# Step order of a two-layer attention and expert kernel planned with tabled priorities, and GpSimd's pauses between row transfers left out

## What was changed

The order of steps is planned in another way, and the durations in the plan are new. Each step gets a number `when` from a table `WHEN` (2,059 numbers, in tenths of a microsecond, cut below), and the plan takes the part with the smallest `at + 0.03 * when`, where `at` is when it can start. So a part whose `when` is 100 us lower is taken first even if it can start up to 3 us later, with the engine idle until then. In the plan alone, a third indirect transfer in a row on GpSimd starts no sooner than 1.0 us after the end of the one before. In the program itself the `pow` after every second `send` is left out, and `s.pause` is read nowhere. The steps, their instructions and their sizes stay as they were.

```diff
 DMA = 16
 
-PAUSE = 1
 
 ROW = DIM + 1
 RETURNED = 2 * GT * P
+WHEN = {
+    "load_rest": (
...
+    "mark": (
+        6149, 4262, 5925, 6702, 8897, 8246, 3461, 9248,),
+    "send": (
+        7901, 7941, 7985, 8040, 8082, 8130, 8040, 8098, 8139, 8188, 8232, 8258, 8205, 8256, 8299, 8337, 8384, 8415, 9554, 9617, 9644,
...
+    "take_back": (
+        4598, 6806, 4908, 5717, 11645, 11285, 11313, 11402,),
+    "add": (
+        10563, 10685, 13786, 13907, 10613, 10734, 13416, 10852, 13462, 12340, 12386, 10974, 9288, 9333, 8189, 8234,),
+    "store": (
+        13889, 15282, 12697, 14853, 10155, 15884, 12610, 13663,),
+}
+
...
+    when: float = 0.0
+    pause: bool = False
...
 
 PARTS = {
-    "load_rest": (("sp", 0.47),), "load_x": (("sp", 0.65),), "fill": (("sp", 0.6),), "load_expert": (("sp", 0.5),),
-    "stats": (("dve", 1.75), ("pool", 1.8)), "norm": (("act", 1.5),), "turn": (("pe", 0.55), ("act", 0.52)),
...
-    "m_park": (("sp", 0.5),), "m_load": (("sp", 1.0),),
-    "score": (("pe", 0.27), ("act", 0.95), ("pool", 0.65)), "values": (("pe", 1.2), ("act", 0.52)),
...
-    "second": (("pe", 0.9), ("act", 0.3), ("sp", 0.5)), "combine": (("pool", 1.0), ("dve", 0.35)), "store": (("sp", 0.5),),
...
-PARTS_MAX = ((("pe", 0.45), ("dve", 1.15)), (("pe", 0.34), ("dve", 1.15)), (("pe", 0.25), ("dve", 0.88)), (("pe", 0.3), ("dve", 1.15)))
+    "load_rest": (("sp", 0.47),), "load_x": (("sp", 0.5),), "fill": (("sp", 0.52),), "load_expert": (("sp", 0.55),),
+    "stats": (("dve", 1.2), ("pool", 1.68)), "norm": (("act", 1.54),), "turn": (("pe", 0.55), ("act", 0.48)),
...
+    "m_park": (("sp", 0.36),), "m_load": (("sp", 1.5),),
+    "score": (("pe", 0.25), ("act", 0.91), ("pool", 0.6)), "values": (("pe", 1.2), ("act", 0.48)),
...
+    "second": (("pe", 0.9), ("act", 0.17), ("sp", 0.5)), "combine": (("pool", 1.26), ("dve", 0.28)), "store": (("sp", 0.45),),
+    "mark": (("dve", 0.1),), "send": (("pool", 1.35),), "take_back": (("sp", 0.95),), "add": (("dve", 1.05),)}
...
+PARTS_MAX = ((("pe", 0.46), ("dve", 1.13)), (("pe", 0.34), ("dve", 1.13)), (("pe", 0.25), ("dve", 0.87)), (("pe", 0.3), ("dve", 1.13)))
...
+INDIRECT = ("scatter", "combine", "send")
+MOST_IN_A_ROW = 2
+PAUSE = 1.0
+URGENCY = 0.03
...
+        for kind, steps in self.by_kind.items():
+            for k, s in enumerate(steps):
+                s.when = WHEN[kind][k] / 10 if kind in WHEN else s.at
...
         left = sum(len(self.parts(s)) for s in self.steps)
+        in_a_row = 0
         while left:
             best = None
             for (engine, kind, x), queue in queues.items():
@@ -656,17 +838,26 @@
                     continue
                 s = queue[k]
                 at = max(ready(s, engine, at_part[id(s)]), free[engine])
-                key = (at, s.at)
+                if kind in INDIRECT and engine == "pool" and in_a_row >= MOST_IN_A_ROW:
+                    at = max(at, free["pool"] + PAUSE)
+                key = (at + URGENCY * s.when, s.when)
                 if at < LATE and (best is None or key < best[0]):
-                    best = (key, (engine, kind, x), s)
-            (at, _), name, s = best
+                    best = (key, (engine, kind, x), s, at)
+            _, name, s, at = best
             engine, k, parts = name[0], at_part[id(s)], self.parts(s)
+            if engine == "pool":
+                late = at - free["pool"]
+                if s.kind in INDIRECT:
+                    s.pause = in_a_row >= MOST_IN_A_ROW and late < 2 * PAUSE
+                    in_a_row = 1 if late >= PAUSE - 1e-6 else in_a_row + 1
+                else:
+                    in_a_row = 0
             heads[name] += 1
             left -= 1
             at_part[id(s)] += 1
             us = parts[k][1]
             free[engine] = at + us
-            s.done[engine] = at + us + (LANDS.get(s.kind, 0.0) if engine == "sp" or (engine == "pool" and s.kind in ("scatter", "combine", "send")) else 0.0)
+            s.done[engine] = at + us + (LANDS.get(s.kind, 0.0) if engine == "sp" or (engine == "pool" and s.kind in INDIRECT) else 0.0)
             self.orders[engine].append(s)
             if k + 1 < len(parts):
...
-            pauses = [0]
-
-            def pause():
-
-                for n in range(PAUSE):
-                    if pauses[0]:
-                        pool.wait_ge(paused, pauses[0])
-                    pool.tensor_tensor(r_small[:, 2, 0:QT], consts[:, C_EPS:C_EPS + QT], consts[:, C_HALF:C_HALF + QT], ALU.pow).then_inc(paused, 1)
-                    pauses[0] += 1
...
             for s in plan.order("pool"):
...
@@ -1259,8 +1440,6 @@
                     pool.wait_ge(read[u.bank], u.after)
                     pool.indirect_dma_start(returned[g][:, :], bass.IndirectOffsetOnAxis(ap=goes_to[g][:, s.x:s.x + 1], axis=0),
                                             kept[slot], None).then_inc(sent_back[slot], DMA)
-                    if s.x % 2:
-                        pause()
```

More of the change, by code:

```diff
@@ L106 @@
 DMA = 16
-PAUSE = 1
 ROW = DIM + 1
 RETURNED = 2 * GT * P
+WHEN = {
+    "load_rest": (
+        -379, -375, -371, -367, -363, -359, -355, -351, -347, -343, -339, -335, -331, -327, -323,),
+    "stats": (
+        1220, 895, 518, 811, 1208, 1135, 1616, 1808, 1681, -2931, 1660, 2214, 2954, 2907, 3081, 2545, 3363, 3385, 3498, 584, 4102, 380,
+        4059, 3926, 5044, 4882, 2572, 3407, 4902, 5806, 5368, 5197, 3314, 5651, 5877, 5533, 6016, 6557, 4995, 7455,),
+    "norm": (
+        5378, 4128, 1111, 1093, 1525, 1487, 2131, 1055, 2031, 1822, 2024, 2297, 2101, 3061, 3101, 4038, 2992, 3454, 3950, 3882, 3806,
+        4375, 4723, 1481, 4448, 4829, 5074, 5026, 5116, 5628, 5056, 4305, 5483, 5448, 5062, 5697, 6804, 6731, 7645, 4691,),
+    "turn": (
+        2190, 197, -595, 1038, 1186, 1311, 1664, 1555, 1919, 1999, 1894, 2457, 2853, 3146, 3662, 3440, 3688, -1125, 3904, 4235, 4756,
+        4569, 5093, 4905, 5384, 5164, 5841, 5523, 6493, 6696, 7092, 6951,),
+    "q0": (
+        -1892, -2265, 723, 951, 1169, 1522, 2191, 2455,),
+    "kv0": (
+        2944, 1500, 760, 1070, 1390, 1852, 2226, 2628,),
+    "mid": (
+        -495, 2892, 3331, -2951, -403, -3670, -2618, -280, 1784, -1655, 369, -1342, -2243, 1750, 3403, 2649, 3135, 3093, 3570, 3996,
+        4242, 3259, 4535, 1828, 5011, 4991, 3149, 5172, 5839, 5670, 4833, 4202,),
+    "park": (
+        1039, -2180, 4103, -53, 1906, 1072, -771, -292, 971, -2622, -300, 279, -380, -73, 4063, 1749, -2045, 1514, -5426, 157, -1449,
+        -2257, -1212, 2953, -1317, 2279, -3365, 2978, -1743, 4542, -1564, -1632,),
+    "stacks": (
+        1721, -3886, 2754, -1517, -806, -1962, 1452, 227, 2020, -3485, 3996, -878, 2574, -1046, 3909, -8215, 2059, -4647, 3876, 1144,
+        4317, 3274, 5753, 2037, 3389, 1968, 4518, 2649, 5583, 57, 4776, 3136,),
+    "max": (
[17 rows of a table added]
+    "load_x": (
+        400, 460, 550, 560, 1004, 1236,),
+    "m_hi": (
+        420, 547, 787, 941, 822, 1029, 1561, 1729, 1868, 2040, 2389, 2605, 2640, 2960, 3078, 3280, 3573, 3830, 4064, 4271, 4511, 4760,
+        5091, 5270, 5311, 5510, 5699, 5833, 5940, 6104, 6457, 6605,),
+    "m_mid": (
+        -154, -28, 835, 989, 1138, 1345, 617, 786, 521, 694, -1774, -1557, 2751, 3071, 3217, 3418, 3506, 3763, 3761, 3968, 4425, 4673,
+        3951, 4131, 5115, 5314, 3714, 3848, 4547, 4711, 6285, 6432,),
+    "m_park": (
+        -5302, -5176, -52, 102, -3517, -3310, -1623, -1454, 261, 433, 2042, 2259, -2454, -2134, 1080, 1281, 2980, 3237, 898, 1105, 1248,
+        1496, 1538, 1718, 2693, 2892, -535, -401, 4584, 4748, 4797, 4945,),
+    "m_load": (
+        718, 845, -1644, -1490, 483, 690, -279, -111, 1946, 2118, 3111, 3327, 65, 385, 3235, 3436, -2561, -2304, -928, -721, -1183, -934,
+        1521, 1701, 3286, 3485, 178, 312, 3592, 3756, -549, -402,),
+    "score": (
[16 rows of a table added]
+    "load_expert": (
+        619, 779, 934, 1094, 1312, 1472, 1661, 1821, 5099, 5179, 5259, 5339, 5533, 5613, 5693, 5773,),
+    "values": (
[7 rows of a table added]
+    "fill": (
+        750, 800, 850, 900, 950, 1000, 3000, 3100, 3200, 3300, 3400, 3500, 3600, 3700, 3800, 3900,),
+    "normalise": (
+        917, 1069, 1290, 1484, 1621, 1822, 1901, 2026, 2373, 2517, 2339, 2609, 2960, 3227, 3757, 3959, 1117, 1379, 4892, 5193, 4949,
+        5142, 5449, 5580, 5715, 5854, 6043, 6291, 6250, 6447, 6830, 6963,),
+    "turn_ctx": (
+        1041, 1424, 1757, 1941, 1964, 3025, 3187, 3517, 4186, 4977, 4900, 4140, 6183, 6299, 6780, 2639,),
+    "project": (
+        1121, 1337, 1810, 2151, 365, 2882, 3527, 3321, 4116, 5010, 5418, 5647, 5759, 6337, 6326, 6979,),
+    "logits": (
+        1302, 1628, 2061, 868, 572, 2404, 3647, 3948, 4786, 5369, 5416, 5647, 6600, 6631, 6892, 7106,),
+    "route": (
+        -523, 3112, 1239, 2689,),
+    "choose": (
+        -2605, 441, 6018, 8340,),
+    "places": (
+        1518, 2920, 5538, 7230,),
+    "scatter": (
[5 rows of a table added]
+    "fetch": (
```

(68 more changed lines are left out.)

## The computation

```python
x = L0_attn_x                                              # (8, 512, 128) f32
x = x + _L0_attn_ref(_layernorm(x), wq, wk, wv, wo)        # 16 query heads, 4 key heads
x = x + _L0_ffn_ref(_layernorm(x), router_w, router_b, w1, w2)   # top-1 expert of 8, silu(a)*g, hidden 512
x = x + _L1_attn_ref(_layernorm(x), W_q, W_dkv, W_uk, W_uv, W_o, ln_gamma, ln_beta)  # keys and values from a latent of 32, rope
x = x + _L1_ffn_ref(_layernorm(x), gate_w, gate_b, w1, b1, w2, b2)     # top-2 experts of 8, relu, hidden 512
# _L1_ffn_ref, cut:
topk_vals, topk_idx = jax.lax.top_k(probs, 2)
h = jax.nn.relu(jnp.einsum('nd,edh->neh', x_flat, w1) + b1)
y = jnp.einsum('neh,eho->neo', h, w2) + b2
out_flat = jnp.einsum('ne,neo->no', dense_gate, y)
```

## The kernel as it stood

| | before |
|---|---|
| median of 3 runs | 1129.2 us (1120.73 to 1133.56) |
| profiled execution, its own time | 1127.09 us |
| its span | 1125.3 us |
| TensorE (PE) busy | 910.3 us, 81% |
| PE weight loads (PEld) busy | 600.8 us, 53% |
| VectorE (DVE) busy | 650.4 us, 58% |
| ScalarE (ACT) busy | 611.6 us, 54% |
| GpSimd (POOL) busy | 558.9 us, 50% |
| granted TensorE clock, mean | 0.897 |
| DMA moved | 142.75 MB |

### One profiled run, no edit

One profiled execution on the slowest core, in us unless ns is written; L12 is line 12 of the kernel. 1 busy time (PEld: TensorE's weight loads), 2 busy tenths in 40 slices (PEclk: granted clock), 3 DMA queues, 4 the chain that ended last, 5 costly groups with the idle time before them and its releaser, 6 DMA issues.

```text
span 1125.3 us, 24941 instructions
## 1 busy us (share of the span) xinstructions
PE 910.3 (81%) x8964; PEld 600.8 (53%) x8964; DVE 650.4 (58%) x1266; ACT 611.6 (54%) x1170; POOL 558.9 (50%) x785
## 2 busy tenths in 40 slices
PE   4788889848998899966998799987599985599861
PEld 2344445415985444433996344543255784498761
DVE  1887988838434787776456767898555150011106
ACT  3187777702454767844534477874368752265431
POOL 3153443460013875565103765657753656628873
PEclk9999999967999888987999769998879996799976
DMA  6446233251763251461662445344311454467646
GB/s 162 114 126 188 63 88 71 71 164 56 239 203 107 75 149 73 89 173 51 222 214 81 79 134 126 78 115 132 89 36 33 129 158 132 125 187 222 177 124 218
DMA packets 136722, 142.75 MB, mean 127 GB/s; under 512 B 35036, under 2 KB 112924, under 8 KB 136444
## 3 DMA queue, kind: packets, MB, share of 16 engines
q1 hardware_dynamic: 130012, 127.61, 41.1%
q0 software_dynamic: 6592, 13.55, 3.7%
HBM read 100.32 MB, written 45.95 MB: 130 GB/s over the span
## 4 chain that ended last, share of the span: by engine, by line
PE 52%; DVE 14%; another core or an unknown queue 8%; ACT 8%; issue 7%; POOL 7%; DMA 3%; SPq 1%; DVEq 0%; ACTq 0%; POOLq 0%
PE psum L1479 12%; PE psum L1411 10%; DVE neg_max L1671 9%; PE psum L1489 8%; PE psum L1393 5%; PE psum L1367 4%; ACT scratch L1601 4%; POOL returned L1260 2%; PE psum L1373 2%; PE psum L1437 2%; POOL scratch L1242 1%; POOL route_small L1188 1%; PE psum L1446 1%; PE psum L1299 1%
## 5 line engine op out<-in xcount | busy, mean ns | idle before, releaser
L1671 DVE TENSOR_REDUCE neg_max<-psum 128x2 f32<-128x768 f32 (+3 forms) x352 | 381.2, 1119 | 112.6 <-PE psum L1373 66.1
L1601 ACT ACTIVATE scratch<-psum 128x1024 f32<-128x1024 f32 x320 | 317.5, 1023 | 115.0 <-PE psum L1393 92.9
L1242 POOL TENSOR_SCALAR_AFFINE_SELECT scratch<-scratch 128x512 f32<-128x512 f32 x256 | 159.5, 638 | 303.7 <-ACT scratch L1601 301.6
L1367 PE MATMUL psum<-k_stack,q_stack 52*128 52x128 bf16 (+3 forms) x1024 | 139.5, 333 | 53.7 <-DVE neg_max L1671 26.2
L1411 PE MATMUL psum<-scratch,values 128*32 128x512 f32 (+3 forms) x2048 | 176.2, 469 | 5.5 <-POOL scratch L1242 4.3
L1479 PE MATMUL psum<-rows_t,w_now 128*128 128x128 f32 x1360 | 179.1, 284 | 1.5 <-issue 0.9
L1489 PE MATMUL psum<-w,hidden_t 128*128 x992 | 142.1, 289 | 36.0 <-DVE w L1668 19.0
L1479 PEld LDWEIGHTS psum<-rows_t,w_now 128*128 128x128 f32 x1360 | 166.7, 198 | 8.2 <-issue 6.0
L1393 PE MATMUL psum<-q_stack,k_stack 55*128 55x512 bf16 (+3 forms) x1024 | 128.4, 324 | 43.4 <-DVE neg_max L1671 16.7
L1489 PEld LDWEIGHTS psum<-w,hidden_t 128*128 128x128 f32 x992 | 127.2, 201 | 46.2 <-issue 45.9
L1637 ACT ACTIVATE hidden_t<-psum,w_now 128x128 f32<-128x128 f32 x312 | 88.3, 370 | 107.5 <-PE psum L1479 65.2
(11 more groups left out here) (124 smaller groups left out, 1001.3 us busy)
## 6 DMA issues: line engine op xcount, KB each, us to landing
w_now<-in_w SPq DMA_DIRECT2D x78, 322.0 KB
w_now<-in_w SPq DMA_DIRECT2D x46, 512.0 KB
q_stack<-q_parts SPq DMA_DIRECT2D x64, 192.0 KB
q_parts<-q_parts SPq DMA_DIRECT2D x16, 384.0 KB, 3.8
k_stack<-k_parts SPq DMA_DIRECT2D x32, 192.0 KB, 3.4
rows_in<-sorted_in SPq DMA_DIRECT2D x18, 258.0 KB
sorted_in<-in_empty_rows SPq DMA_DIRECT2D x8, 516.0 KB
q_parts<-q_parts SPq DMA_DIRECT2D x16, 256.0 KB, 3.4
```

What stands on the lines that cost most here:

```text
L1242: pool.affine_select(out=diag, in_=diag, compare_op=ALU.is_ge, fill=0.0, base=0, pattern=[[0, 4], [1, P]], channel_multiplier=-1).then_inc ...
L1367: pe.matmul(out[:, j * width:(j + 1) * width], q_stack[i][rows, pair, t * P:(t + 1) * P], k_stack[i][rows, k_of(layer, pair), 0:width], st ...
L1601: act.activation(expd[s.slot], psum[:, u.bank:u.bank + 2, :], ACT.Exp, scale=SCALE).then_inc(read[u.bank], 1)
L1671: return dve.tensor_reduce(out=out, in_=in_, axis=AX, op=op, negate=negate)
```

## Forecast, written ahead of the run

The prediction took TensorE to bound most of the chain and GpSimd's sends the tail. From 1129 us it took 11 for the pauses and 24 for the new order: 1094 us, range 1062 to 1130.

## On the chip

The kernel now needs 2.9% less time.

The changed kernel takes 1095.97 us (median of 4, 1091.18 to 1100.45) beside 1130.84 us for the kernel before (median of 4), a ratio of 0.9706 with a 95% interval of 0.9643 to 0.9768. Its profiled execution took 1100.45 us with a span of 1098.6 us.

A forecast was written before the change was run, and what follows sets the result against it.

The forecast's parts named there:

- term for the pauses: Last 60 us: about 16 pauses at 0.95 us leave GpSimd's send chain (15 us); TensorE then limits, so 11 us gained.
- TensorE's room lies in the stages with overlap: Where experts and attention overlap, 17 to 19% is room for better order; estimated gain 24 us over first 1040 us.
- The way to the slower side: Fixed orders make engines wait for late urgent steps: 30 us added over sixteen sequences, 1148 us; slower by over 1%: 0.09.

## Looking back

### Why the forecast of 1094 us came close although its term for the pauses was wrong

**The main cause.** The kernel went from 1131 to 1096 us. The order planned with the table's priorities keeps TensorE fuller while experts and attention overlap: up to 850 us it is idle for 99 us, not 142. The new order brings more than the whole gain, and leaving out the pauses takes some of it back. One step at a time the medians are:

| kernel | us |
|---|---|
| before | 1131 |
| its pauses left out | 1132 |
| also planned with the new durations and spacing | 1153 |
| also the rule of start + 0.03 x priority, with the schedule's times as priorities | 1130 |
| also the table's numbers as priorities: the changed kernel | 1096 |
| the changed kernel with the pauses put back | 1085 |

At equal pauses the planning changed as a whole gives 1131 to 1085 us, 46 us. Of the last 34 us without pauses (1130 to 1096), the table's numbers alone are the cause, and 30 arise before 850 us: TensorE is idle for 129 us of that stretch with the schedule's times and for 99 us with the table. The waits that shrink with the table's numbers are those between TensorE's score matmuls and VectorE's row maxima: TensorE's idle time ahead of the matmuls falls from 86 to 41 us over the whole span, VectorE's ahead of the row maxima from 88.7 to 71.6 us. Beside the kernel before the latter falls further, from 112.6 us, but 34 us of that fall (45.1 to 11.4) are waits for signals that TensorE gives late, which go with long rows of transfers; the new plan has broken up the two rows of 16 in this part, and the plan with the schedule's times had done so too.

**That TensorE's room lies in the stages with overlap: right.** The forecast took 24 us for the new order, an eighth of an estimated 187 us of idle time up to 1040 us (177 us by the trace). The eighth was a guess: no row stood behind it. TensorE's idle time fell by 43 us up to 850 us and rose by 10 us behind it. The place was right, the size too small: with the pauses out of both kernels the new order brings 36 us (1132 to 1096 us).

**That the pauses cost 11 us in the tail: wrong.** The forecast saw two transfers in a row start 1.26 us apart, 2.21 us with a pause between them, and called transfers in a row free of stalls. That was read on GpSimd's own timeline, and GpSimd indeed loses nothing. The others do. Without the pauses the kernel before took 1131.7 us, as with them (1131.1), and not 11 us less: VectorE's waits for sent tiles fell by 28 us from 900 us on (33.7 to 5.8), and its waits for late signals of TensorE rose by 39 us (38.1 to 77.5). TensorE, which was to become the limit, is still idle for 36 of the last 88 us; its signals to the others come later. In the new order the pauses are worth 11 us in place of costing 11 (1096 without them, 1085 with them).

How long ScalarE and VectorE wait for an update of a TensorE semaphore that comes over 1.5 us after the recorded end of its matmul (the profile names the releaser of such waits "remote"), in the whole of each trace:

| kernel | us |
|---|---|
| before | 156 |
| before, its pauses after sends left out | 214 |
| before, pauses after scatters too | 24 |
| changed (no pauses) | 104 |
| changed, a short addition after every second send | 119 |
| changed, a `pow` after every second send | 61 |
| changed, a `pow` after every second send and scatter | 6 |

In the timeline of the changed kernel these lines show such a wait, inside a row of 20 scatters that lasts from 869.5 to 894.5 us (start, length, engine, operation, [idle before <- releaser]):

```profile
879.90 1.09 PE L1641 MATMUL psum<-consts,rows_in 128*128 128x128 f32 x4 [3.15 <-DVE w L1847]
...
890.96 0.96 POOL L1434 DMA_INDIRECT sorted_in<-xn_half,rows_of  x1 [0.31 <-issue]
892.18 0.60 ACT L1676 ACTIVATE rows_t<-psum 128x512 f32<-128x512 f32 x1 [16.73 <-remote]
```

TensorE's transposes end by 880.99 us (ends of TensorE are modelled), and ScalarE starts to copy their result at 892.18, over 11 us later. In the program this copy waits for nothing but two semaphores of TensorE, and the update that ends the wait is that of these transposes. With a pause after every second scatter and send the same pair of steps (L1654 and L1689 there, L1641 and L1676 above) looks like this, elsewhere in the same phase:

```profile
868.56 1.04 POOL L1378 TENSOR_TENSOR route_small<-consts 128x4 f32<-128x4 f32 x1
...
869.07 0.66 PE L1654 MATMUL psum<-consts,rows_in 128*128 128x128 f32 x4 [2.69 <-DMA rows_in<-sorted_in]
869.76 0.60 ACT L1689 ACTIVATE rows_t<-psum 128x512 f32<-128x512 f32 x1 [4.68 <-PE psum L1654]
869.80 1.03 POOL L1443 DMA_INDIRECT sorted_in<-xn_half,rows_of  x1 [0.20 <-issue]
```

ScalarE starts 0.03 us after the transposes end. TensorE's stretches of the two traces over this phase of scatters, the changed kernel first:

```profile
core 0: us, PE busy (x) PEld busy (x) DVE busy (x) ACT busy (x) POOL busy (x), PEclk, DMA share, GB/s
869.50:894.50 25.00, 9.57 (x54) 8.71 (x54) 2.26 (x10) 2.77 (x9) 19.15 (x20) 0.64 0.41 115
```

```profile
862.00:893.00 31.00, 21.22 (x137) 19.77 (x137) 3.04 (x15) 10.23 (x34) 26.35 (x27) 0.78 0.47 139
```

TensorE is busy 9.6 of 25 us with the row unbroken and 21.2 of 31 with pauses. The Trainium skill, page "Perfetto Trace Analysis", section "DMA Instruction — SWDGE (GPSIMD)", says that the recorded end of such an instruction is when its descriptors are written and not when the data have moved. The trace agrees: the send that starts at 1053.62 us in the changed kernel has a record of 0.96 us and lands 2.22 us after its start.

**Is the table's gain the same effect, as its order breaks two of the three rows of 16 scatters? No.** The plan with the schedule's times in place of the table breaks the same two rows, and it still takes 34 us more. And the kernel before with pauses after every second scatter took 1116 us beside 1130; the changed kernel with pauses after scatters and sends took 1057 us beside 1125. By their ratios to the kernel before (0.9872 and 0.9382) the new order is still 5.0% faster with all rows short. Short rows are a gain of their own: 14 us in the old order, and in the new one, each median taken relative to that of the kernel before timed beside it, 34 us (11 from pauses after sends and 23 from those after scatters). How much of the change's own 35 us the two broken rows are was not run; breaking all three in the old order gave 14 us.

**The way to the slower side: a loss was there, for another reason, and was outweighed.** The forecast feared that an order planned to wait would cost up to 30 us. The new durations and the spacing without priorities did cost 21 us (1132 to 1153 us), though with the old greedy rule and so not for the reason given. The rule that lets the plan idle won 23 us.

**The sum.** 1129 - 11 - 24 = 1094 us stands beside 1096 us by luck: the term for the pauses promised 11 us that did not come, and the one for the order was 12 us too small. Neither was known to that accuracy.

**What stays open.** What a row of transfers blocks. ScalarE and VectorE wait for signals of TensorE, and TensorE for them in turn; as the ends of matmuls are modelled, the traces don't tell whether TensorE finishes late or only its signal comes late. The Trainium skill, page "GPSIMD Engine Reference", section "8. Key points", says that GpSimd shares its SBUF interfaces with VectorE. The waits here are for TensorE, and no run shows whether that sharing has a part in them. Nor were the new durations run apart from the spacing in the plan, or a gap between 0.39 and 1.26 us.

### What to carry to other kernels

An operation that looks wasted on one engine's timeline can be what lets the other engines run: before it is taken out, look at what VectorE, ScalarE and TensorE do in a stretch that has none. Where GpSimd issues many indirect transfers, try rows of no more than two with a microsecond of other work between, which was worth 14 us in one order and 34 in the other. Where a profile of one core names a releaser "remote", look up in the program which semaphores the waiting instruction can be waiting for. With fixed orders, priorities matter as much as durations: in this kernel new durations and spacing under a greedy rule lost 21 us, and the new rule with the table's priorities over them gave 57.

### What the runs showed of the hardware

A row of indirect transfers on GpSimd, each a record of 0.96 us with a gap of 0.30 us, holds up the other engines while it lasts: TensorE was busy 9.1, 6.0 and 10.7 of 20 us in rows of 16. What the others wait for is TensorE's semaphores, whose updates come up to 11 us after the recorded end of the matmul in the changed kernel. A gap of 1.26 us with a `pow` of 1.04 us after every second transfer lifts this (14 us for scatters in the old order; 11 us for sends and 23 us more for scatters in the new one), and the waits for such late signals fall from 104 to 6 us. A gap of 0.39 us with an addition of 0.2 us does not: 1099 us, as without pauses.
